# Experts by slots in DRAM for three quarters of the tokens, attention in three sets

### Which function is being tuned?

```python
x = x + _L0_xattn_ref(_layernorm(x), ctx_1024, mask, Wq, bq, Wk, bk, Wv, bv, Wo, bo)  # one head of width 128
x = x + _L0_ffn_ref(_layernorm(x), gate_w, w13_weight, w2_weight)

# _L0_xattn_ref
scores = jnp.einsum('bqh,bkh->bqk', Q, K) / jnp.sqrt(jnp.float32(hid))
scores = jnp.where(key_mask[:, None, :], scores, jnp.float32(-1000000000.0))
attn = jax.nn.softmax(scores, axis=-1)
return jnp.einsum('bqk,bkh->bqh', attn, V) @ Wo + bo

# _L0_ffn_ref: 4 groups of 2 experts, the best 2 groups kept, the best 2 experts of those
scores = jax.nn.softmax(x @ gate_w.T, axis=-1)
topk_ids, topk_w = _grouped_topk(scores)          # weights add up to 1
combine = jnp.zeros((T, N_EXPERTS)).at[arange(T)[:, None], topk_ids].add(topk_w)
gu = jnp.einsum('th,eih->tei', x, w13_weight)     # 8 x 512 x 128
act = jax.nn.silu(gu[..., :256]) * gu[..., 256:] * combine[:, :, None]
out = jnp.einsum('tei,ehi->th', act, w2_weight)   # 8 x 128 x 256
```

### What was edited?

The first two token tiles still go through all eight experts. For the other six, each token's row (its normed 128 values and four numbers) is scattered by GpSimd to two slots in DRAM, one in the area of each of its experts; the ranks that give the slots are made by matmuls with a triangle of ones. SyncE then loads 19 tiles of 128 slots, whose expert numbers are read into registers. Each tile is transposed, split into high and low parts, multiplied by its expert's weights (tokens stationary, 512 columns moving), passed through Silu, transposed back, multiplied by the down weights, scaled by its routing weight and scattered by GpSimd to DRAM by token. At the end both results of every token are read back and added. The slots are cleared in DRAM beforehand. Attention goes in sets of two, four and two token tiles, still in 20 steps; the slot tokens' gate logits are single matmuls and not split. The down weights take the place of the raw gate and up weights in SBUF.

`AT` is 6, `ROUTED` 768, `ST` 19; `SOONER` equals the number of experts, so all eight dense rounds come ahead of the slots.

```diff
+SETS = ((0, 2), (2, 6), (6, 8))
...
+ROW = P + 4
+CUTS = (0, 4, 11, 19)
+SOONER = 8
...
+    DENSE = SETS[0][1]
+    AT = NT - DENSE
+    ROUTED = AT * P
+    ST = (TOP * ROUTED + E * (P - 1)) // P
+    SLOTS = E * ROUTED
...
+    slots_d = nc.dram_tensor("slots_d", (SLOTS + P, ROW), F32).ap()
+    inner_d = nc.dram_tensor("inner_d", (TOP * ROUTED + ST * P, P), F32).ap()
...
+        O_BANK = (5, 6, 5)
+        SET_BANK = (7, 6, 5)
+        RANK_BANK, Y_BANK = 7, 4
+        SLOT_BANK, PROD_BANK, INNER_BANK = (5, 6), (2, 3), (4, 7)
+        PAIRS = BT // 2
+        STEPS = [(0, 2 * n, 2) for n in range(PAIRS)] + [(1, n, 1) for n in range(BT)] + [
+            (2, 2 * n, 2) for n in range(PAIRS)]
+        LAST = (PAIRS, PAIRS + BT, 2 * PAIRS + BT)
...
+                sp.wait_ge(w_lo, E)
+                sp.dma_start(w2, w2_t).then_inc(w2_in, 16)
+                sp.wait_ge(blank_ok, 1)
+                sp.dma_start(slots_d.rearrange("(n p) c -> p n c", p=P),
+                             blank[:, :].unsqueeze(1).to_broadcast([P, SLOTS // P + 1, ROW])).then_inc(blank_in, 16)
...
+            sp.wait_ge(first_ok, 1)
+            sp.wait_ge(rows_sent, TOP * AT * 16)
+            for j in range(ST):
+                begin = sp.value_load(first_i[0:1, j:j + 1], min_val=0, max_val=SLOTS)
+                sp.dma_start(slots[:, j, :], slots_d[bass.ds(begin, P), :]).then_inc(slot_in[j], 16)
...
+            back = inner_d[0:TOP * ROUTED, :].rearrange("(t k p) c -> p (t k) c", p=P, k=TOP)
+            sp.wait_ge(inner_sent, ST * 16)
+            for n in range(2):
+                t0, t1 = n * AT // 2, (n + 1) * AT // 2
+                sp.dma_start(inner_n[:, t0:t1, :, :].rearrange("p t k c -> p (t k) c"),
+                             back[:, TOP * t0:TOP * t1, :]).then_inc(back_in[n], 16)
+            sp.wait_ge(y_ok, DENSE * E)
+            sp.dma_start(rows[:, 0:DENSE, :], x1[:, 0:DENSE, :]).then_inc(out_sent, 16)
+            for n in range(2):
+                t0, t1 = DENSE + n * AT // 2, DENSE + (n + 1) * AT // 2
+                sp.wait_ge(sum_ok, n + 1)
                 sp.dma_start(rows[:, t0:t1, :], x1[:, t0:t1, :]).then_inc(out_sent, 16)
...
+            root_offset(2)
+            pool.wait_ge(blank_in, 16)
+            for s in (1, 2):
+                pool.wait_ge(norm2_x, SETS[s][1])
+                pool.wait_ge(row_ok, 4 * s)
+                for t in range(SETS[s][0] - DENSE, SETS[s][1] - DENSE):
+                    for k in range(TOP):
+                        g.indirect_dma_start(slots_d, bass.IndirectOffsetOnAxis(ap=place_i[:, k, t:t + 1], axis=0),
+                                             row[:, t, :], None).then_inc(rows_sent, 16)
+            for j in range(ST):
+                pool.wait_ge(target_ok, 1 if j < CUTS[1] else 2 if j < CUTS[2] else 3)
+                pool.wait_ge(inner_ok, j + 1)
+                g.indirect_dma_start(inner_d, bass.IndirectOffsetOnAxis(ap=target_i[:, j:j + 1], axis=0),
+                                     inner[:, j, :], None).then_inc(inner_sent, 16)
...
+            def silu_slots(j):
+                act.wait_ge(sg_ps, j + 1)
+                if j > 1:
+                    act.wait_ge(sprod_ok, j - 1)
+                s_.activation(silu_s[:, j % 2, :], bank[j % 2][:, 0:2 * P], ACT.Silu).then_inc(ssilu_ok, 1)
+            def turned_prod(j):
+                act.wait_ge(sturn_ps, j + 1)
+                if j > 1:
+                    act.wait_ge(inner_ps, j - 1)
+                s_.activation(prod_t[:, j % 2, :], bank[PROD_BANK[j % 2]][:, 0:2 * P], ACT.Copy).then_inc(sturn_ok, 1)
+            slots_high(0)
+            slots_high(1)
+            for j in range(ST):
+                silu_slots(j)
+                if j + 2 < ST:
+                    slots_high(j + 2)
+                if j > 0:
+                    turned_prod(j - 1)
+            turned_prod(ST - 1)
...
+            def places(s):
+                place, at, one, t = small(s, 64, E), spare(s, 2), spare(s, 4), slice(SETS[s][0] - DENSE,
+                                                                                     SETS[s][1] - DENSE)
+                ranks = bank[RANK_BANK][:, 0:size(s) * E].rearrange("p (t n) -> p t n", n=E)
+                dve.wait_ge(rank_ps, s)
+                chain.step(v.tensor_tensor(at, ranks, area[:, :].unsqueeze(1).to_broadcast([P, size(s), E]), ALU.add))
+                for k in range(TOP):
+                    chain.step(v.scalar_tensor_tensor(one, place, float(k), at, ALU.is_equal, ALU.mult))
+                    chain.step(v.tensor_reduce(place_f[:, k, t], one, X, ALU.add))
+                v.tensor_copy(place_i[:, :, t], place_f[:, :, t]).then_inc(row_ok, 1)
+                v.tensor_copy(row[:, t, P + 1], place_f[:, 0, t]).then_inc(row_ok, 1)
+                dve.wait_ge(lean_ok, s + 1)
+                v.tensor_scalar(row[:, t, P + 2], lean[:, those(s)], 0.5, 0.5, ALU.mult, ALU.add).then_inc(row_ok, 1)
+                v.tensor_scalar(row[:, t, P + 3], lean[:, those(s)], -0.5, 0.5, ALU.mult, ALU.add).then_inc(row_ok, 1)
+            def slot_tiles():
+                counts = bank[RANK_BANK][:, 64:64 + E]
+                wide = [P, ST, E]
+                chain.step(v.tensor_tensor(steps[:, :, :], counts.unsqueeze(2).to_broadcast([P, E, AT]), steps[:, :, :],
+                                           ALU.is_gt))
...
+                v.tensor_scalar(first_i[:, :], first[:, :], float(SLOTS), None, ALU.min).then_inc(first_ok, 1)
+                chain.step(v.tensor_reduce(expert[:, :], over[:, :, :], X, ALU.add))
+                v.tensor_scalar(weight_i[:, :], expert[:, :], float(E - 1), float(4 * P), ALU.min,
+                                ALU.mult).then_inc(weight_ok, 1)
...
+            def slot_targets(n):
+                j = slice(CUTS[n], CUTS[n + 1])
+                for i in range(j.start, j.stop):
+                    dve.wait_ge(slot_in[i], 16)
+                who, best, w_best, w_second = (slots[:, j, P + i] for i in range(4))
+                chain.step(v.tensor_scalar(target[:, j], best, 1.0, None, ALU.add))
...
+                v.tensor_tensor(target_i[:, j], target[:, j], nobody[:, j], ALU.add).then_inc(target_ok, 1)
...
+            residuals(2)
+            squares(2)
+            route_combine(0)
+            for e in range(SOONER):
+                gated(e)
+                if e > 0:
+                    weighed(e - 1)
+                if e == 1:
                     route_groups(1)
                     route_experts(1)
+                if e == 3:
+                    places(1)
+                    route_groups(2)
+                    route_experts(2)
+                if e == 4:
+                    places(2)
+                    slot_tiles()
+            weighed(SOONER - 1)
+            def gated_slots(j):
+                dve.wait_ge(ssilu_ok, j + 1)
+                if j > 1:
+                    dve.wait_ge(sturn_ps, j - 1)
+                v.tensor_tensor(prod_s[:, j % 2, :], silu_s[:, j % 2, :], bank[j % 2][:, 2 * P:4 * P],
+                                ALU.mult).then_inc(sprod_ok, 1)
+            def slots_low(j):
+                dve.wait_ge(slot_hi, j + 1)
+                v.tensor_tensor(tile(q_p[1], DENSE + j % 3), bank[SLOT_BANK[j % 2]][:, 0:P],
+                                f(tile(q_p[0], DENSE + j % 3)), ALU.subtract).then_inc(slot_lo, 1)
+            def shared(j):
+                dve.wait_ge(inner_ps, j + 1)
+                if j == 0:
+                    dve.wait_ge(share_ok, 1)
+                v.tensor_scalar(inner[:, j, :], bank[INNER_BANK[j % 2]][:, 0:P], share[:, j:j + 1], None,
+                                ALU.mult).then_inc(inner_ok, 1)
+            slots_low(0)
+            slots_low(1)
+            for j in range(ST):
+                gated_slots(j)
+                if j + 2 < ST:
+                    slots_low(j + 2)
+                if j == 0:
+                    slot_targets(0)
+                if j > 1:
+                    if j - 2 in CUTS[1:3]:
+                        dve.wait_ge(share_ok, CUTS.index(j - 2) + 1)
+                    shared(j - 2)
+                if j == CUTS[1]:
+                    slot_targets(1)
+                if j == CUTS[2]:
+                    slot_targets(2)
+            shared(ST - 2)
+            shared(ST - 1)
+            for n in range(2):
+                t0, t1 = n * AT // 2, (n + 1) * AT // 2
+                to = x1[:, DENSE + t0:DENSE + t1, :]
+                dve.wait_ge(back_in[n], 16)
+                chain.step(v.tensor_tensor(to, to, inner_n[:, t0:t1, 0, :], ALU.add))
+                v.tensor_tensor(to, to, inner_n[:, t0:t1, 1, :], ALU.add).then_inc(sum_ok, 1)
...
+            def gate_up(e):
+                if e == 0:
+                    pe.wait_ge(xt2_lo, 1)
                     pe.wait_ge(w_lo, E)
+                if e > 1:
+                    pe.wait_ge(prod_ok, e - 1)
+                x_h = [columns(w, 0) for w in xt_p]
```

(195 more changed lines are left out.)

574 lines of the change are left out of this document (313 added, 261 removed).

### What does the profiler show before the change?

One profiled execution on the slowest core, in us unless ns is written; L12 is line 12 of the kernel. 1 busy time (PEld: TensorE's weight loads), 2 busy tenths in 40 slices (PEclk: granted clock), 3 DMA queues, 4 the chain that ended last, 5 costly groups with the idle time before them and its releaser, 6 DMA issues.

```text
span 145.4 us, 2131 instructions
## 1 busy us (share of the span) xinstructions
PE 129.9 (89%) x717; PEld 102.7 (71%) x717; DVE 83.7 (58%) x272; ACT 55.4 (38%) x98; POOL 25.0 (17%) x43
## 2 busy tenths in 40 slices
PE   0794998499999999991999999999999999999992
PEld 0442766476664766680788998889998899988991
DVE  0667888683340480179828438985556555464553
ACT  0456029866637447407334113322133311333110
POOL 6203006999940002000300000000000000000000
PEclk9999999999999999999599999999999999999999
DMA  3949600000000000070000000000002000000002
GB/s 104 295 114 419 291 0 0 5 0 0 0 2 0 0 5 0 0 288 0 0 0 2 5 0 0 0 0 5 0 0 72 0 0 7 0 0 0 0 0 72
DMA packets 3721, 6.13 MB, mean 42 GB/s; under 512 B 512, under 2 KB 2944, under 8 KB 3456
## 3 DMA queue, kind: packets, MB, share of 16 engines
q1 hardware_dynamic: 3136, 5.67, 11.4%
q10 hardware_dynamic: 576, 0.34, 0.8%
HBM read 5.49 MB, written 0.52 MB: 41 GB/s over the span
## 4 chain that ended last, share of the span: by engine, by line
PE 77%; ACT 7%; DVE 6%; DMA 4%; issue 3%; SPq 1%; DVEq 0%; ACTq 0%
PE bank L638 13%; PE bank L639 12%; PE bank L640 12%; PE bank L691 11%; PE bank L784 9%; PE bank L783 9%; PE bank L685 6%; ACT prob L320 4%; DMA keys_t<-in_ctx_t 4%; PE bank L730 1%; PE bank L662 1%; DVE x L610 1%; ACT L393 1%; ACT q_p_hi L325 1%; PE bank L649 1%
## 5 line engine op out<-in xcount | busy, mean ns | idle before, releaser
L398 ACT ACTIVATE prob<-bank 128x512 f32<-128x512 f32 x32 | 19.0, 596 | 48.8 <-PE bank L640 48.8
L598 DVE TENSOR_TENSOR prob<-prob,bank 128x512 f32<-128x512 f32 x32 | 22.0, 687 | 14.1 <-PE bank L640 9.1
L638 PE MATMUL bank<-q_p_hi,w_p_hi 128*128 128x512 f32 x64 | 27.2, 425 | 3.1 <-DVE prob L598 3.1
L610 DVE SCALAR_TENSOR_TENSOR x<-bank,comb,x 128x128 f32<-128x128 f32 x64 | 17.9, 344 | 14.6 <-PE bank L784 14.6
L639 PE MATMUL bank<-q_p_lo,w_p_hi 128*128 128x512 f32 x64 | 25.7, 401 | 0.0
L640 PE MATMUL bank<-q_p_hi,w_p_lo 128*128 128x512 f32 x64 | 25.5, 398 | 0.0
L784 PE MATMUL bank<-w,prob 128*128 128x128 f32 x128 | 24.7, 275 | 0.0
L783 PE MATMUL bank<-w,prob 128*128 128x128 f32 x128 | 24.7, 274 | 0.0
L783 PEld LDWEIGHTS bank<-w,prob 128*128 128x128 f32 x128 | 20.4, 191 | 1.1
L691 PE MATMUL bank<-p_t,keys_n 128*128 128x512 f32 x40 | 19.9, 592 | 0.0
L784 PEld LDWEIGHTS bank<-w,prob 128*128 128x128 f32 x128 | 19.4, 192 | 0.0
(11 more groups left out here) (107 smaller groups left out, 127.0 us busy)
## 6 DMA issues: line engine op xcount, KB each, us to landing
w_f<-in_w_t SPq DMA_DIRECT2D x1, 2048.0 KB, 9.0
w<-in_w_t SPq DMA_DIRECT2D x1, 1024.0 KB, 4.7
keys_n<-in_ctx_n SPq DMA_DIRECT2D x1, 640.0 KB, 4.5
x_n<-in_x SPq DMA_DIRECT2D x2, 256.0 KB, 3.9
keys_t<-in_ctx_t SPq DMA_DIRECT2D x2, 256.0 KB, 5.2
w_all<-in_weights ACTq DMA_DIRECT2D x1, 256.0 KB, 3.6
out<-x SPq DMA_DIRECT2D x1, 256.0 KB, 2.3
out<-x SPq DMA_DIRECT2D x2, 128.0 KB, 1.9
```

The costliest lines, as they stand in the source:

```text
L398: s.activation(silu[:, u % 2, :], bank[2 * (u % 2)][:, :], ACT.Silu).then_inc(silu_ok, 1)
L598: v.tensor_tensor(prod[:, n % PRODS, :], silu[:, n % 2, :], bank[2 * (n % 2) + 1][:, :], ALU.mult).then_inc(prod_ok, 1)
L610: v.scalar_tensor_tensor(x1[:, t, :], y_place(m, i), comb[:, t, e:e + 1], x1[:, t, :], ALU.mult, ALU.add).then_inc(y_ok, 1)
L638: mm(out, lhs[0], rhs[0], start=start, stop=False, **grouped)
```

### How long did it take before?

| | |
|---|---|
| median of 3 runs | 148.45 us (147.91 to 149.65) |
| the profiled execution | 147.49 us, span 145.4 us |
| TensorE busy | 129.9 us, 89% of the span |
| VectorE busy | 83.7 us, 58% |
| ScalarE busy | 55.4 us, 38% |
| GpSimd busy | 25.0 us, 17% |
| the chain that ended last, by engine | PE 77%, ACT 7%, DVE 6%, DMA 4% |

### Did it help?

Slower: a run takes 2.4% more time than it did.

The changed kernel takes 152.45 us (151.53 to 152.54, median of 4) against 148.54 us before: 1.0241 times as long, 95% interval 1.0168 to 1.0314. Slower, and 9 us away from the forecast of 143.5. (Ratios here leave out disturbed executions, so they need not equal the ratio of two medians.)

The account below looks back on a forecast made before the run. TensorE bounds the old expert stage; after the change a VectorE-bound dense part until 92 us, first slot tile near 95, slot tiles until 132 and a 9 us tail give 141 us of span, about 3 less than the time: 143.5 us, range 131 to 157.

Parts of the forecast that it names:

- the slot tiles: Expert stage, 19 tiles of routed rows: 1.7 to 1.9 us each plus some 4 us of target arithmetic, about 37 us, until 132.
- the dense part: Expert stage, eight rounds on two token tiles: about 30 us, bound by VectorE with routing between rounds, until 92 us.
- attention's end: Attention in three sets, before the expert stage: should end at about the old time, so its gain counted as nil.
- the gap: Between dense part and slot tiles: scatter and slot loads, about 2 us each, put the first slot tile near 95 us.
- the tail: Kernel's end, new and serial: last scatter, read back, two sums, store; three transfers of about 2 us plus arithmetic, some 9 us.
- The way in which it might have been slower: Slot part: short waits slow TensorE, scatters cost over 2 us, a tile 2.5 us, time 156 us; slower overall given 0.3.

### Why was the prediction wrong?

The forecast was 143.5 us, faster; measured were 152.45 us against 148.54, slower.

**The main cause.** The expert stage, from the first dense product to the end, did not get shorter: 82.2 us against 82.4, although TensorE is busy in it for 56.2 us and not 76.5. The saved work came back as idle time, 26.0 us and not 5.9. Of it 17.1 us lie in two holes on a serial chain through DRAM: 4.7 us before the slot tiles (the 19 tiles of routed rows), for GpSimd's row scatters, and 12.4 us at the end, for the way back (the kernel before has 2.9 us at its end). With the way back left out alone the kernel took 145.06 us, in one execution. With half of the row scatters left out it took 148.06 us (median of ten; four of them at 145.0 to 146.3, six at 148.0 to 148.6), where it took 152.45 with all. With the stage only equal, attention's later end, 68.4 and not 62.96 us, is what makes the whole slower; with its start put back in the old order the ratio fell from 1.0241 to 1.0116.

**Right in its number: the dense part.** The eight rounds on the first two token tiles were forecast at about 30 us, held by VectorE's routing between them, and took 29.8 us. The wait for VectorE is there, 5.5 us of TensorE's time. But the parts do not add up as forecast: VectorE was busy for 22.9 us and not 28, TensorE for 24.1 and not about 18 (eight rounds of 2.2 us), so neither engine was full, and they waited for one another. That the sum came out is in part luck.

**Wrong: attention's end "at about the old time", its gain "counted as nil".** This is the step that failed most, a term put at nothing without a row to show it: attention ended 5.5 us later, and with it the dense part, at 98.2 and not 92 us (0.7 us of that is the forecast's own: from 62.96 us, 30 us end at 93). About 1.4 us are lost ahead of the first scores, in the six products that make the keys, which took 3.82 us and not 2.50; their instructions are the same, and why they ran slower is open. Of the other 4.1 us, 2.9 us came with a 2.2 us wait of TensorE for a row of biases and the lower clock (0.57 granted over 4 us) that followed it; with the old order both were gone. In another execution, with attention as it is in the change, the same wait was followed by a clock of 1.00, and from the first scores to the first dense product it was 1.5 us less. The last 1.2 us are not separated from the rest of what is new in attention. The order of VectorE's queue, in which the bias row stands behind three token tiles' scores, would have shown the wait.

**Nearly right: the gap and the slot tiles.** From the dense part to the first slot tile 3 us were forecast and 4.7 measured: the scatters were priced as an ordinary transfer of about 2 us, and twelve of them come one after the other, 1.27 us apart. The 19 tiles were forecast at 37 us and took 35.3, in other parts than forecast: in steady state one every 1.47 us and not 1.7 to 1.9 (28 us for 19), the rest is the first and last tiles' way through three engines, the lower clock after the gap, late slot loads and the three bursts of arithmetic on VectorE for the rows to scatter to. With the clock at 1.00 and no late load they took 33.1 us.

**Mis-sized: the tail.** The forecast had the last scatter, the read back, two sums and the store one after another, at 9 us. The order was right, and it took 12.4 us. The read back was priced like a short transfer of 2 us, but the two transfers of 384 KB landed after 4.1 us (median). The scatters landed after 2.2 to 2.3 us, as priced. The Trainium skill, page "DMA: Bandwidth & Descriptors", section "Anatomy of one DMA — SWDGE (gpsimd) path", gives for a DMA that GpSimd issues about 2.0 us fixed and the bytes at 436 GB/s, an estimate of 2.2 us for a scatter of 64 or 66 KB; the trace agrees. The read back is issued by SyncE, so that figure is not for it.

So in the chain of ends: dense part 6.2 us late, gap 1.7 more, tiles 1.7 less, tail 3.4 more, 9.6 in all, which is 150.6 us of span and not 141. The time was 1.9 us above the span, where the forecast took about 3.

**The way in which it might have been slower, as forecast, was another one.** Scatters of over 2 us each and tiles of 2.5 us did not happen: scatters come every 1.27 us, tiles every 1.47. The lower clock did come after the wait, but for some 6 us at the first slot tiles and not throughout. Three dense rounds moved behind the slot tiles, to fill the idle end, made it 155.77 us and did not start the slot tiles any earlier (103.8 us): the slots of all routed rows are computed ahead of those rounds, and the scatters follow one another from there.

### What carries over to other kernels?

When a change saves work on the busiest engine but routes data through DRAM, write down the new chain from the last input to the first use and from the last result to the end, price each transfer by a row of its own size, and set that against the saved work: here 20.3 us less work on TensorE in the stage against 20.1 us more idle time. A reordering that comes along "at no cost" has to be priced by who waits for whom in each engine's queue, and with what the clock may lose behind a long wait of TensorE: the same wait of 2.2 us was followed by a clock of 0.57 in one execution and of 1.00 in another. Filling an idle stretch helps only if what is moved there was on the path before.

### What did the runs show of the hardware that was not expected?

VectorE's norm of four token tiles took 1.11 us, and 3.35 us when GpSimd's addition over 128x1024 elements and its casts ran beside it, while GpSimd's addition kept its time (2.41 us against 2.36). One execution shows it, in which the bias row was summed earlier and GpSimd's addition with it. The Trainium skill, page "SBUF — State Buffer", section "Who interferes with whom", says that VectorE and GpSimd share a pair of ports which one instruction holds until its end, and that `tensor_scalar`, the operation here, can be one that needs it; that agrees with the trace.

Reading a slot number into a register and starting the load that depends on it took SyncE about 1.13 us per slot tile (19 loads issued from 101.1 to 121.5 us), nearly the pace of the tiles themselves.

After a wait of 4.65 us TensorE ran at the lower level of its clock (0.50 granted over the next 4 us): the first slot product took 0.79 us, and 0.50 us, at 1.00, with half of the scatters left out, where the tiles followed the dense part at once. But with the return and attention's wait taken out as well the tiles also followed at once, after a wait of 0.95 us, and the product took 0.79 us again, at 0.50. So the long wait is not needed for the lower clock, and what decides is not shown.
